# Feed-forward's first norm and weight splits spread over the last cross sequence, and a reordered tail

**Profile.** The page is one execution under the profiler, slowest core; times in us unless marked ns, Lnnn a source line. Parts: engine busy times, 40 slices in busy tenths (PEclk is TensorE's granted clock), DMA queues, the critical chain, the costliest instruction groups (busy, mean ns, idle before and its releaser), DMA issues. The chain is left out here.

```text
span 3002.8 us, 75839 instructions
## 1 busy us (share of the span) xinstructions
PE 2948.3 (98%) x25480; PEld 2576.8 (86%) x25480; DVE 2266.5 (75%) x3346; ACT 1852.1 (62%) x5622; POOL 1432.5 (48%) x980
## 2 busy tenths in 40 slices
PE   7999999999999999999999999999999979999999
PEld 6888888888888888788888888888888868888888
DVE  6777777777777777788888888888888856566664
ACT  6666666666666666677776777777777733332322
POOL 4555555555555555655555555555555531111110
PEclk9999999999999999999999999999999989999999
DMA  8787888888888888888888888888888841112211
GB/s 243 235 245 241 245 244 243 244 245 244 243 244 244 245 244 242 274 259 256 256 256 255 256 254 255 260 256 253 257 256 254 250 138 56 56 63 66 67 56 36
DMA packets 475244, 640.80 MB, mean 213 GB/s; under 512 B 58944, under 2 KB 405952, under 8 KB 474944
## 3 DMA queue, kind: packets, MB, share of 16 engines
q1 hardware_dynamic: 473824, 639.96, 70.5%
q10 hardware_dynamic: 1376, 0.27, 0.1%
HBM read 338.57 MB, written 301.47 MB: 213 GB/s over the span
## 5 line engine op out<-in xcount | busy, mean ns | idle before, releaser
L634 POOL TENSOR_TENSOR at_probs<-at_probs,at_row_inv 128x1024 f32<-128x1024 f32 x512 | 969.6, 1894 | 1037.0 <-DVE at_row_inv L835 1036.7
L683 ACT ACTIVATE at_probs<-at_ps_s,at_neg_max 128x256 f32<-128x256 f32 x2048 | 940.5, 474 | 171.7 <-DVE at_neg_max L808 154.1
L808 DVE TENSOR_REDUCE at_neg_max<-at_ps_s 128x4 f32<-128x1024 f32 x512 | 624.8, 1220 | 194.7 <-PE at_ps_s L981 191.0
L827 DVE STREAM_TRANSPOSE at_blocks<-at_probs 128x1024 f32<-128x1024 f32 x512 | 630.2, 1231 | 2.0 <-POOL at_probs L634 1.7
L1000 PE MATMUL at_ps_o<-at_probs_t,at_v 128*64 128x256 f32 x4096 | 500.4, 386 | 3.3 <-DMA at_probs_t<-at_turns 3.3
L736 ACT ACTIVATE at_qk_hi<-at_ps_qk 128x512 fp32r<-128x512 f32 x512 | 305.9, 597 | 304.0 <-PE at_ps_s L981 184.7
L913 PE MATMUL at_ps_qk<-at_h_hi,w_hi 128*128 128x256 f32 x1536 | 427.6, 301 | 11.3 <-ACT at_h_hi L706 4.9
L683 ACT ACTIVATION_READ_ACCUMULATOR at_probs<-at_ps_s,at_neg_max 128x1 f32 x2048 | 423.0, 207 | 1.1 <-issue 1.1
L1000 PEld LDWEIGHTS at_ps_o<-at_probs_t,at_v 128*64 128x64 f32 x4096 | 272.0, 137 | 150.1 <-issue 4.1
L913 PE MATMUL at_ps_qk<-at_h_hi,w_lo 128*128 128x256 f32 x1536 | 396.5, 280 | 0.0
L913 PEld LDWEIGHTS at_ps_qk<-at_h_hi,w_hi 128*128 128x128 f32 x1536 | 289.0, 188 | 117.4 <-issue 104.9
(11 more groups left out here) (110 smaller groups left out, 6620.0 us busy)
## 6 DMA issues: line engine op xcount, KB each, us to landing
at_turns<-at_blocks SPq DMA_DIRECT2D x2048, 128.0 KB, 2.5
at_probs_t<-at_turns SPq DMA_DIRECT2D x512, 512.0 KB, 4.4
at_xt<-in_x SPq DMA_DIRECT2D x32, 256.0 KB, 5.2
at_xres<-in_x SPq DMA_DIRECT2D x32, 256.0 KB, 3.1
after_self_attention<-at_yout SPq DMA_DIRECT2D x32, 256.0 KB, 2.6
at_xt<-after_self_attention SPq DMA_DIRECT2D x32, 256.0 KB, 5.5
at_xres<-after_self_attention SPq DMA_DIRECT2D x32, 256.0 KB, 3.5
after_cross_attention<-at_yout SPq DMA_DIRECT2D x32, 256.0 KB, 2.5
```

Of the source, the lines that this page charges most:

```text
L634: pool.tensor_tensor(tile, tile, scale, ALU.mult).then_inc(probs_ready, 1)
L683: last = act.activation(probs[:, slot % 2, h, t], scores[:, slot % 2, h, t], ACT.Exp, bias=neg_max[:, slot % 2, i:i + 1], accum_out=row_su ...
L808: nc.vector.tensor_reduce(neg_max[:, slot].rearrange("p (h t) -> p h t", h=2), scores[:, slot], AX_X, ALU.max, negate=True).then_inc(neg_m ...
L827: nc.vector.transpose(blocks[:, slot].rearrange("p (j a q) -> p a j q", j=QUADS, q=QUAD), probs[:, slot].rearrange("p h t (k j q) -> p (h ...
```

**Starting point.**

| | us |
|---|---|
| median of 3 executions (lowest, highest) | 3004.51 (2999.59, 3005.87) |
| profiled execution: time, span | 3004.63, 3002.8 |
| TensorE busy, share of the span | 2948.3, 98% |
| VectorE, ScalarE, GpSimd busy | 75%, 62%, 48% |
| steady self sequence, output to output (125.16 to 162.80) | 37.6 |
| last cross sequence, output to output (2368.67 to 2404.77) | 36.1 |
| tail: output of the sequence before the last (2404.77) to the feed-forward's first matmul (2449.41) | 44.6 |
| tail, 2404.80 to 2449.41: TensorE busy, granted clock | 26.08, 0.74 |
| last cross sequence, 2368.20 to 2404.80: TensorE, VectorE, ScalarE, GpSimd busy | 36.54, 29.43, 25.85, 18.50 |

**Computes.**

```python
h = _ln(x, g1, be1)
x = _attn(h, h, Wq1, Wk1, Wv1, Wo1, bo1) + x
h = _ln(x, g2, be2)
x = _attn(h, context, Wq2, Wk2, Wv2, Wo2, bo2) + x
h = _ln(x, g3, be3)
y = h @ Wp + bp
a, gate = (y[..., :FF_HID], y[..., FF_HID:])
x = a * jax.nn.gelu(gate, approximate=False) @ W2 + b2 + x
```

**Patch.** x of the feed-forward's first group is loaded at the start of the last cross sequence instead of in the tail. Its statistics go to VectorE in two pieces of two tiles in steps 2 and 4 of that sequence, the aggregation and the power (GpSimd) to step 4, the norm's first two tiles to step 6 and the other two to the tail's step 0. ScalarE splits weight parts 0 to 3 at the ends of that sequence's four steps and part 4 in the tail; the low parts of 0 and 1 are GpSimd's in that sequence, 2 and 3 GpSimd's in the tail, and 4 VectorE's in the tail. In the tail, TensorE's transposes of the normed x and ScalarE's scaling move from step 4 to step 0. In step 2 of the tail the low part of o stands behind the last two turns instead of in front of them, the residual's load moves from step 2 to step 0, and the load of the last two turned pairs waits for an explicit count.

```diff
--- before.py
+++ after.py
@@ -355,6 +355,27 @@
             last = nc.vector.tensor_scalar(self.xnorm[:, t], self.xt[:, parity, t], self.meanvar[:, t, 0:1],
                                            self.rstd[:, t:t + 1], ALU.subtract, ALU.mult)
         last.then_inc(self.xnorm_ready, 1)
+
+    def stats_first(self, nc, dve, tiles):
+        dve.wait_ge(self.x_loaded[0], 16)
+        for t in tiles:
+            nc.vector.bn_stats(self.stats[:, t], self.xt[:, 0, t]).then_inc(self.stats_ready, 1)
+
+    def meanvar_first(self, nc, dve):
+        dve.wait_ge(self.stats_ready, GT)
+        nc.vector.memset(self.pause[:], 0.0)
+        for t in range(GT):
+            nc.vector.bn_aggr(self.meanvar[:, t], self.stats[:, t]).then_inc(self.meanvar_ready, 1)
+        dve.wait_ge(self.meanvar_ready, GT)
+        nc.vector.tensor_scalar(self.var_eps[:], self.meanvar[:, :, 1], EPS, None, ALU.add).then_inc(self.var_ready, 1)
+
+    def apply_first(self, nc, dve, tiles):
+        dve.wait_ge(self.rstd_ready, 1)
+        for t in tiles:
+            last = nc.vector.tensor_scalar(self.xnorm[:, t], self.xt[:, 0, t], self.meanvar[:, t, 0:1],
+                                           self.rstd[:, t:t + 1], ALU.subtract, ALU.mult)
+        if tiles[-1] == GT - 1:
+            last.then_inc(self.xnorm_ready, 1)
 
     def turn(self, nc, dve, b):
 
@@ -553,6 +574,8 @@
                              ).then_inc(turn_loaded[slot % RING], 16)
 
             def step(b, p, part, stage):
+                if part == DRAIN and p == 4:
+                    sp.wait_ge(pv_done, PAIRS * b - RING)
                 for pair in (p, p + 1):
                     if alive(part, pair, LOADED):
                         load_turn(b, pair)
@@ -571,9 +594,9 @@
                     store(b - 1, stage_behind(part, stage))
                 if part == SEAM and p == 0:
                     ff.load_consts(nc, sp)
-                if part == DRAIN and p == 0:
+                if part == LAST and stage == CROSS and p == 0:
                     ff.load_first(sp)
-                if part != FIRST and p == 2:
+                if part != FIRST and p == (0 if part == DRAIN else 2):
                     if counts(c := 16 * (b - 1)):
                         sp.wait_ge(y_stored, c)
                     load_residual(b - 1, stage_behind(part, stage))
@@ -634,9 +657,12 @@
                 pool.tensor_tensor(tile, tile, scale, ALU.mult).then_inc(probs_ready, 1)
 
             def step(b, p, part, stage):
-                for pair in (p, p + 1):
-                    if alive(part, pair, NORMED):
-                        normalise(b, pair)
+                if alive(part, p, NORMED):
+                    normalise(b, p)
+                if part == DRAIN and p == 0:
+                    ff_w.split_low(pool, 2)
+                if alive(part, p + 1, NORMED):
+                    normalise(b, p + 1)
                 if part != FIRST and p == 4:
                     residual(b - 1, stage_behind(part, stage))
                 if ahead(part, stage) and p == 2:
@@ -648,11 +674,12 @@
                     low_h(b + 1)
                     if stage_ahead(part, stage) == CROSS:
                         low_context(b + 1 - n)
+                if part == LAST and stage == CROSS and p == 4:
+                    ff.norm_power(pool, 0)
+                if part == LAST and stage == CROSS and p in (2, 6):
+                    ff_w.split_low(pool, p // 4)
                 if part == DRAIN and p == 2:
-                    ff.norm_power(pool, 0)
-                if part == DRAIN and p in (2, 4):
-                    for i in (p - 1, p):
-                        ff_w.split_low(pool, i)
+                    ff_w.split_low(pool, 3)
 
             norm_power(0)
             norm_apply(0)
@@ -758,11 +785,11 @@
                         exps(g + 1 - EXPS, (p + 1 - EXPS) % RING, h)
                 if (split_turn(b, part, stage), p) in CROSS_HIGH:
                     weights[CROSS].split_high_half(act, *CROSS_HIGH[split_turn(b, part, stage), p])
-                if part == DRAIN and p < 6:
-                    for i in ((0,), (1, 2), (3, 4))[p // 2]:
-                        ff_w.split_high(act, i)
-                if part == DRAIN and p == 4:
+                if part == LAST and stage == CROSS:
+                    ff_w.split_high(act, p // 2)
+                if part == DRAIN and p == 0:
                     ff.scale_first(act, (ps_qk, ps_misc))
+                    ff_w.split_high(act, 4)
 
             weights[SELF].split_high(act, "wq")
             weights[SELF].split_high(act, "wk")
@@ -845,7 +872,7 @@
                 g = PAIRS * b + p
                 if alive(part, p, NORMED):
                     inverse(b, p)
-                if alive(part, p, PROJECTED):
+                if alive(part, p, PROJECTED) and not (part == DRAIN and p == 2):
                     low_o(b, p)
                 if alive(part, p, TURNED):
                     turn(b, p)
@@ -855,10 +882,18 @@
                     output(b - 1)
                 if alive(part, p + 1, TURNED):
                     turn(b, p + 1)
+                if part == DRAIN and p == 0:
+                    ff.apply_first(nc, dve, range(2, GT))
                 if alive(part, p + 1, NORMED):
                     inverse(b, p + 1)
                 if ahead(part, stage) and p == 2:
                     norm_stats(b + 1)
+                if part == LAST and stage == CROSS and p in (2, 4):
+                    ff.stats_first(nc, dve, range(p - 2, p))
+                if part == LAST and stage == CROSS and p == 4:
+                    ff.meanvar_first(nc, dve)
+                if part == LAST and stage == CROSS and p == 6:
+                    ff.apply_first(nc, dve, range(2))
                 if alive(part, p, SCORES):
                     maxima(g - SCORES, (p - SCORES) % 2)
                 if part != DRAIN:
@@ -871,13 +906,10 @@
                     maxima(g + 1 - SCORES, (p + 1 - SCORES) % 2)
                 if (split_turn(b, part, stage), p) in CROSS_LOW_DVE:
                     weights[CROSS].split_low_half(nc.vector, *CROSS_LOW_DVE[split_turn(b, part, stage), p])
-                if part == DRAIN and p == 0:
-                    ff_w.split_low(nc.vector, 0)
-                    ff.norm_stats(nc, dve, 0, 0)
                 if part == DRAIN and p == 2:
-                    ff.norm_apply(nc, dve, 0, 0)
-                if part == DRAIN and p == 4:
+                    low_o(b, p)
                     ff.low_first(nc, dve)
+                    ff_w.split_low(nc.vector, 4)
 
             norm_stats(0)
             for w in ("wq", "wk", "wv"):
@@ -1031,11 +1063,12 @@
                     transpose_context(b + 1)
                 if ahead(part, stage) and p == TURN_H:
                     transpose_h(b + 1, stage_ahead(part, stage))
-                if part == DRAIN and p == 4:
-                    ff.transpose_first(nc, pe, (ps_qk, ps_misc))
                 for pair in (p, p + 1):
                     if alive(part, pair, SCORES):
                         score(b, pair)
+                if part == DRAIN and p == 0:
+                    pe.wait_ge(v_ready, PAIRS // 2 * b)
+                    ff.transpose_first(nc, pe, (ps_qk, ps_misc))
                 for pair in (p, p + 1):
                     if alive(part, pair, WEIGHTED):
                         weigh(b, pair)
```

**Estimate beforehand.** TensorE was taken to bound the stage before the tail, with waits for o's low part in the tail. Waits -6.6, clock -2 and sequence +1.8 made about -6.8 us: 2998.0 us, range 2992.5 to 3003.5.

**Outcome.** The kernel needs nearly the same time, 0.13% less.

| | before | after |
|---|---|---|
| median of 22 executions (lowest, highest), us | 3003.88 (2999.59, 3006.77) | 3000.23 (2996.04, 3004.63) |
| last cross sequence, output to output | 36.10 | 39.25 |
| tail, output of the sequence before the last to the last output | 42.93 | 37.83 |
| TensorE busy and granted clock in the tail | 26.10, 0.75 | 23.44, 0.82 |
| last output to the feed-forward's first matmul | 1.71 | 1.70 |

The ratio is 0.9987, with a 95% interval of 0.9981 to 0.9993: the change saves 3.65 us by the medians. In the trace the tail gives 5.10 us, and the last cross sequence takes 3.15 of them back.

What follows compares the result with a forecast made beforehand.

Steps and rivals of the forecast that it cites:

- the four waits: TensorE's idle times in the tail before the low part of o: 16.8 us to fall to 10.2, 6.6 us saved.
- the price in the sequence: Last cross sequence, now carrying splits and statistics: 1.8 us lost, taken from self sequences with splits, 39.9 us against 37.6.
- What bounds the kernel: TensorE before the tail, cross sequences back to back at 36.5 us; in the tail it idles 16.8 us for o's low part.
- VectorE's small pieces: Last cross sequence: less is added on VectorE than in the self sequences with splits, so the loss is only 1.8 us.
- The first wait of the tail: TensorE's first wait for the low part of o in the tail: 1.99 us before, forecast at 2.0.
- The second wait: TensorE's second tail wait, 7.93 us: shrinks only to some 5.6, with the low part of o starting near 2424.4.
- The last two waits: TensorE's third and fourth tail waits, 3.08 and 3.79 us: fall to the bare conversion, 0.6 + 0.7, 1.3 us each.
- The clock: Tail, granted clock 0.5 to 0.8: fewer pauses may bring it back earlier, an estimated 2 us saved.
- The other side: Weight parts stall TensorE and drop its clock, ScalarE's queue delays o: 5 us lost, 3 gained or fewer, about 3007; slower 0.06.

**Why the direction was right and the size half of what was forecast.**

**Main cause.** The kernel became 3.65 us faster (3003.88 to 3000.23, ratio 0.9987, interval 0.9981 to 0.9993), where 6.8 were forecast. That is 0.12%: a gain of over 0.2% had been given a chance of 0.52, and a change within 0.2%, which came, 0.42. The tail shortened by 5.10 us in the trace (42.93 to 37.83), and the last cross sequence, which took over the preparation, grew by 3.15 us (36.10 to 39.25). The gain comes at the tail's very end: counted from the output in front of it, the third wait for the low part of o still ended 2.0 us later than before, and the fourth 3.9 us earlier. The largest miss of the forecast is in the four waits, 2.5 us saved where 6.6 were forecast, and next comes the price in the sequence, 3.15 for 1.8. Inserted pieces stand behind both: ScalarE's weight parts lengthened the sequence, and one of them and two tiles of the norm on VectorE made the tail's first wait 2.4 us longer, which was forecast as unchanged. Most of the price in the sequence is a matter of place: ScalarE's weight parts of 1.07 us stood in front of the high part of o, which the next output products wait for. With the same four parts in a gap of ScalarE where it waits for the scores anyway, the sequence took 36.53 us and the ratio to the kernel before was 0.9978 (0.9968 to 0.9989).

**What bounds the kernel: TensorE in the sequences, the waits for the low part of o in the tail.** Right. TensorE filled 36.54 of 36.60 us of the last sequence before, and idled for the low part of o four times in the tail, 16.8 us in all. The 36.5 us a sequence were read a little short: the steady cross sequences took 36.9 and the last one 36.1.

**The price in the sequence, forecast at 1.8 us.** This step was mis-sized; it measured 3.15. The 1.8 came from self sequences with weight splits, 39.9 us against a steady 37.6, and was then lowered because VectorE had less to do. The very sequence behind the 39.9 took 38.9 to 43.1 us in the eight traces, so it was no firm base. It should have been read from ScalarE's order instead: before the change the high part of o followed the exponentials directly, and the output products came 0.6 us after the low part. A piece of 1.07 us in front of it cost a TensorE that otherwise never waited about 0.85 us in each of the first two steps: the steps went from 8.84, 8.83 and 8.85 us to 9.67, 9.69 and 10.66. With the pieces in the gap the first two were 8.84 again, so ScalarE's work itself costs nothing there. The third stayed at 9.64: VectorE's statistics are in it, with a piece of 4 elements a row that took 0.91 us beside GpSimd, and TensorE still waited 0.30 us for VectorE in it. That this piece is the cause is argued from the trace; no run moved it alone.

**VectorE's small pieces.** They were counted as nearly free, and one was not. Two tiles of the norm took 2.28 us beside GpSimd's product, and the row maxima and exponentials behind them were late. With these two tiles moved to the tail all four took 1.44 us there, the step fell from 11.09 to 9.53 us, and the ratio to the kernel before was 0.9982 (0.9973 to 0.9991). The trace of the kernel before had shown it already: its four tiles took 5.26 us beside 4.71 us of GpSimd's work. The Trainium skill's page "SBUF — State Buffer", section "Who interferes with whom", says that a tensor_scalar of VectorE in a mode with two ports and a GpSimd instruction exclude each other, and that "the other **fully blocks** (not throttle)". The trace agrees: of the changed kernel's four tiles the slowest took 1985 ns and the fastest 372, and the pair with the slow one ended 0.15 us after GpSimd's instruction.

**The first wait of the tail, forecast as unchanged at 2.0 us.** Wrong: 4.38. Both causes above meet there. Without the weight part in front it was 3.44, without the norm 2.94; the two savings, 0.94 and 1.44, add up to the growth of 2.39 from 1.99. No run took both pieces away.

**The second wait, forecast to fall from 7.93 to 5.6 us.** Mis-sized: it fell to 7.04 only. The 5.6 is itself a larger saving than the forecast's own times give. The low part of o was to start 0.25 us earlier (2424.4 for 2424.65), and the transposes moved in front of this wait fill 1.0 us more (1.8 at the lower clock), so 5.9 to 6.7. In the changed kernel the exponentials of the last pair ended about 3.1 us later, counted from the output in front of the tail, than in the kernel before (17.8 for 14.7), and the forecast took them as unmoved. They began 2.75 us later, behind the longer first wait. Also the fifth weight part has 2048 columns and took 1.89 us, where 1.06 had been assumed. With that part behind the high part of o, the low part of o began with the end of the last turn, and the path to the feed-forward was 0.85 us shorter (ratio to the kernel before 0.9983, interval 0.9973 to 0.9992).

**The last two waits, forecast at 1.3 us each.** Right: 1.43 and 1.42, for 3.08 and 3.79. Moving the feed-forward's pieces out is what shortens them: before, the norm stood in front of the third low part of o, and the feed-forward's own low part, 2.95 us, in front of the fourth. They stayed at 1.43 and 1.41 with the last turns again behind the low part of o. With the new order alone the fourth stayed long, 4.39, and the third was 1.43 only behind a second wait of 11.37. Without the new order, though, the products with v of the last pairs waited 1.37 and 0.99 us for their loads, which the forecast's sum didn't name, the stretch up to the feed-forward was 3.0 and 3.8 us longer in two traces, and the gain was gone (ratio to the kernel before 1.0011 with 1.0002 to 1.0020, then 1.0003 with 0.9994 to 1.0013).

**The clock, estimated at 2 us.** In this trace right in direction, and of about that size: the same 167 matmuls of the tail took 23.44 us for 26.10, at a mean granted clock of 0.82 for 0.75. But the size isn't firm: two traces of one kernel, the changed one with its last turns moved back, had 24.87 and 26.53 us. The feed-forward's first matmuls didn't gain: from the first of them to its first down product took 10.13 us before and 10.03 after. It took 8.40 us, all at full clock, with the weight parts in the gap. A shorter tail isn't the whole reason: of the two traces just named, both with a longer tail, one had 8.47 us there and the other 11.09.

**The other side.** A stall in every step with a falling clock, 5 us lost, and a part of o in the tail held back by the longer ScalarE queue were named as the way to a slower kernel. The stalls came, at 3.15 us, and the low part of o began 2.6 us later than before, counted from the output in front of the tail (22.5 us for 19.9). The stalls didn't lower TensorE's clock, which stayed at 1.00 in the steps of the sequence, and what they took stayed below the 5.10 us that the tail gave. The other side had that gain at 3 us or fewer.

**Both halves are needed.** Preparation moved without the new order gave no gain (1.0011 and 1.0003). The new order alone, on the kernel before, gave 1.0002 (0.9993 to 1.0011), no difference that can be told. Together they gave 3.65 us.

**Open.** The traces of before and after differ by 1.96 us up to the feed-forward's first matmul and by 1.04 in the feed-forward, the medians by 3.65. Executions vary by some 8 us, upstream of the change as well: the two sequences at the passage from self to cross attention took 78.5 to 82.1 us together in the eight traces. So one trace of each doesn't locate the rest. By the measured terms the forecast's sum is 2.5 us of waits and 2.7 of faster matmuls, less 3.15, so 2.0 us. That the measured 3.65 lies nearer to the forecast than this is not explained by its terms.

**What to carry to other kernels.**

Work moved from an idle tail into a saturated stage was nearly free here only where the engine's own queue had a gap: look in the timeline for the idle time in front of an instruction that waits for something else, and put the piece there, not at the end of the step. Ask of every inserted piece what stands right behind it on its engine, and what runs on GpSimd at that moment. And where a tail is a chain over several engines, removing work from it and reordering it can each be worth nothing alone.

**What the runs showed of the hardware.**

- A VectorE tensor_scalar of 128x256 float32 in SBUF took 0.37 to 0.47 us alone and up to 1.99 us beside a GpSimd tensor_tensor; four of them took 1.44 us alone and 5.26 beside GpSimd in the kernel before; a row of 128x4 took 0.17 us in the kernel before and 0.91 us in the changed one, where GpSimd's product ran until 0.03 us before its end.
- The granted clock counted in this tail about as much as its waits (2.66 and 2.5 us). At about half of full speed, the lower of its two levels (1.2 GHz), a product with 256 columns took 0.41 us instead of 0.28, and in these tails the low stretches followed long waits of TensorE. In the changed kernel's tail, in stretches of 5 us, it was 0.50 with TensorE busy for 1.64 us, 0.55 with 4.79, and full in the next:

```profile
2430.00:2435.00 5.00, 1.64 (x7) 1.64 (x8) 3.63 (x4) 2.58 (x3) 3.59 (x3) 0.50 0.94 264
...
2435.00:2440.00 5.00, 4.79 (x23) 2.71 (x21) 1.88 (x1) 0.16 (x1) 0.00 (x0) 0.55 0.58 202
...
2440.00:2445.00 5.00, 3.57 (x28) 2.55 (x28) 0.69 (x1) 0.60 (x2) 0.00 (x0) 1.00 0.00 0
```

- ScalarE pauses in the first exponentials of the tail for 1.51 us in the kernel before, 1.82 after the change and up to 2.34 us in the other kernels, with nothing in the profile to wait for. It recurs in the tail's first exponentials in all eight traces. Its cause is open; no run tried it.
